# Unused bf16 matmuls between TensorE's steps of the second layer norm and the router, and two PSUM banks instead of three for the turned convolution

## The diff under test

The turned convolution uses banks 0 and 1 by turns, and a new helper issues n matmuls of 128 columns on the bf16 identity into the first 128 columns of bank 2, which nobody reads. They wait for nothing and signal nothing. The tiles are turned in another order: 10 and 11 behind the first two turn_tokens, 14 behind turn_tokens(3, 3).

```diff
             def conv_out_bank(u):
-                return psum[:, u % 3, :]
+                return psum[:, u % 2, :]
...
                 def turn_conv(u):
                     b, hc = u // 2, u % 2
-                    if u >= 3:
-                        pe.wait_ge(res2, u - 2)
+                    if u >= 2:
+                        pe.wait_ge(res2, u - 1)
...
-                for u in range(12):
+                def keep_busy(n):
+
+                    for _ in range(n):
+                        mm(psum[:, 2, 0:P], identb[:], identb[:], start=True, stop=True)
+
+                for u in range(10):
                     turn_conv(u)
+                    keep_busy(12)
+                keep_busy(36)
                 turn_tokens(0, 0)
+                keep_busy(12)
                 turn_tokens(1, 1)
-                for u in range(12, 15):
+                for u in range(10, 14):
                     turn_conv(u)
+                    keep_busy(12)
                 logits(0)
                 turn_tokens(2, 2)
+                keep_busy(12)
                 logits(1)
                 turn_logits(0)
                 turn_tokens(3, 3)
+                keep_busy(12)
+                turn_conv(14)
                 turn_conv(15)
+                keep_busy(24)
                 for c in range(2, NA):
                     logits(c)
+                    keep_busy(12)
                     turn_logits(c - 1)
                     if c + 2 < NA:
                         turn_tokens(c + 2, c + 2)
+                        keep_busy(12)
```

## What the kernel has to compute

```python
x = _layernorm(x + _L0_attn_ref(x, w_qkv, w_proj))             # causal attention, ternary weights
x = _layernorm(x + _L0_xattn_ref(ctx, ctx, x, ssm_kernel, D, 8))  # long convolution of k*v, times q
x = _layernorm(x + _L0_ffn_ref(x, router_w, wg, wu, wd, sg, su, sd))

# _L0_ffn_ref, cut:
gates = jax.nn.softmax(xf @ router_w.T, axis=-1)               # 8 experts
topv, topi = lax.top_k(gates, 2)
masked = zeros.at[rows, topi].set(topv); masked /= masked.sum(-1) + EPS
routed = sum over e of (_silu(xf @ wg_e) * (xf @ wu_e) @ wd_e) * masked[:, e]
shared = _silu(xf @ sg) * (xf @ su) @ sd
```

## Where the time went without the edit

| | |
|---|---|
| median of 3 runs | 1190.51 us (1173.55 to 1190.64) |
| profiled execution | 1185.97 us, span 1183.9 us |
| PE busy | 1033.9 us (87%) |
| DVE busy | 768.8 us (65%) |
| ACT busy | 487.4 us (41%) |
| mean granted TensorE clock | 0.924 |

### Its profile

The page is one execution under the profiler, slowest core; times in us unless marked ns, Lnnn a source line. Parts: engine busy times, 40 slices in busy tenths (PEclk is TensorE's granted clock), DMA queues, the critical chain, the costliest instruction groups (busy, mean ns, idle before and its releaser), DMA issues.

```text
span 1183.9 us, 20200 instructions
## 1 busy us (share of the span) xinstructions
PE 1033.9 (87%) x7064; PEld 892.2 (75%) x7064; DVE 768.8 (65%) x1614; ACT 487.4 (41%) x776; POOL 282.5 (24%) x417
## 2 busy tenths in 40 slices
PE   1489869889886799999558999999999999999995
PEld 1367647666665677777445999999999999999994
DVE  6756646666765579999871533566666666665666
ACT  1435554456454300000252221466565655654322
POOL 1411011011121167777530073000000000003432
PEclk9869887889898799999875999999999999999998
DMA  7441993343130012122400063477777777664433
GB/s 286 89 90 31 327 291 111 65 90 77 24 78 2 19 46 56 56 54 54 146 1 1 1 264 131 153 222 239 239 237 223 249 243 240 209 200 146 137 123 107
DMA packets 98965, 158.51 MB, mean 134 GB/s; under 512 B 7032, under 2 KB 55288, under 8 KB 98912
## 3 DMA queue, kind: packets, MB, share of 16 engines
q1 hardware_dynamic: 93792, 141.02, 40.1%
q0 software_dynamic: 5120, 16.78, 4.3%
HBM read 99.89 MB, written 36.78 MB: 115 GB/s over the span
## 4 chain that ended last, share of the span: by engine, by line
PE 46%; DVE 4%; issue 1%; ACT 1%; POOLq 0%; ACTq 0%
PE psum L1821 27%; PE psum L1840 13%; PE psum L1752 2%; PE psum L1776 2%; PE psum L1744 1%; DVE stats L1515 1%; DVE xs L1512 1%; PE psum L1785 1%; PE psum L1733 0%; DVE got L1644 0%; DVE xs L1649 0%; DVE n L1528 0%; DVE ve L1521 0%; DVE xl L1606 0%; ACT xs L1421 0%
## 5 line engine op out<-in xcount | busy, mean ns | idle before, releaser
L1038 PE MATMUL psum<-kv,toep 128*128 128x288 f32 x640 | 155.6, 406 | 0.8 <-ACT cT L936 0.8
L1038 PEld LDWEIGHTS psum<-kv,toep 128*128 128x128 f32 x640 | 121.4, 190 | 34.7 <-ACT cT L936 1.0
L1821 PE MATMUL psum<-xh,wh_g 128*128 128x256 f32 (+1 forms) x468 | 134.2, 287 | 0.0
L1821 PE MATMUL psum<-xl,wh_u 128*128 128x256 f32 (+1 forms) x468 | 131.8, 282 | 0.0
L1821 PE MATMUL psum<-xl,wh_g 128*128 128x256 f32 (+1 forms) x468 | 131.5, 281 | 0.0
L1821 PE MATMUL psum<-xh,wl_u 128*128 128x256 f32 (+1 forms) x468 | 131.4, 281 | 0.0
L1821 PE MATMUL psum<-xh,wh_u 128*128 128x256 f32 (+1 forms) x468 | 131.3, 281 | 0.0
L1821 PE MATMUL psum<-xh,wl_g 128*128 128x256 f32 (+1 forms) x468 | 131.0, 280 | 0.0
L1367 POOL DMA_INDIRECT got<-yg,slot_i x32 | 32.0, 999 | 404.4 <-DMA yg<-yout 361.4
L1431 ACT ACTIVATE hh<-hr 128x256 fp32r<-128x256 f32 (+1 forms) x117 | 49.0, 419 | 149.3 <-DVE hr L1615 149.3
L1615 DVE TENSOR_TENSOR hr<-sil,psum 128x256 f32<-128x256 f32 (+1 forms) x117 | 48.7, 416 | 75.2 <-ACT sil L1427 75.2
(11 more groups left out here) (249 smaller groups left out, 2502.1 us busy)
## 6 DMA issues: line engine op xcount, KB each, us to landing
stg_g<-in_wg SPq DMA_DIRECT2D x23, 704.0 KB, 4.4
stg_u<-in_wu SPq DMA_DIRECT2D x23, 704.0 KB, 4.4
xg<-zero SPq DMA_DIRECT2D x1, 11776.0 KB, 34.3
stg_d<-in_wd SPq DMA_DIRECT2D x23, 512.0 KB, 4.1
xrow<-xg SPq DMA_DIRECT2D x23, 512.0 KB, 5.4
yg<-yout SPq DMA_DIRECT2D x23, 512.0 KB, 5.0
toep<-krow SPq DMA_DIRECT2D x32, 256.0 KB, 3.1
qst<-hi SPq DMA_DIRECT2D x48, 128.0 KB, 2.5
```

What stands on the lines that cost most here:

```text
L1038: ins = mm(psum[:, 4 * e + lb, :].rearrange("p (b n) -> p b n", n=YROW)[:, :, 0:PAIRN], toep[e][:, d], kv[e][:, mb * B:(mb + 1) * B, :], s ...
L1821: ins = mm(psum[0:w, f, i * J:(i + 1) * J], ww[j.wp][i][:, k, f0:f0 + w], xx[j.xe][:, k, :], start=(k == 0 and ww is wh and xx is xh), sto ...
```

## A guess before measuring

VectorE was taken to bound the stage up to the first logits, TensorE at lower clock the chain from the third chunk. 8.5 us lost less 5.5 back made 3 us slower: 1193 us, 8 in 10 between 1178 and 1206.

## On the chip

Change in run time: +0.8%.

| | before | after |
|---|---|---|
| median (20 runs each) | 1182.75 us (1170.8 to 1204.64) | 1189.72 us (1182.73 to 1205.2) |
| ratio, 95% interval | | 1.008 [1.0049, 1.0111] |
| profiled execution | 1185.97 us | 1189.72 us |
| span of it | 1183.9 us | 1188.0 us |
| PE busy | 1033.9 us (87%) | 1046.1 us (88%) |

The kernel became 0.8% slower, 6 to 13 us, although TensorE was granted more clock. The ratios in this document leave out the runs that took over 1.5% more than the fastest run of the same kernel (here 5 of 20 before and 2 of 20 after), while the medians are of all runs and differ by 7.0 us. The median of before over 20 runs lies 8 us under that of the first three runs.

What follows compares the result with a forecast made beforehand.

Steps and rivals of the forecast that it cites:

- The fillers about double the time per tile at the start, and the fourth addition ends 3 us later: First tiles, turned at 0.85 us each at low clock: with fillers the cadence about doubles; fourth addition about 3 us later.
- Two banks cost the second group 0.7 us: Second group of tiles and additions before the first logits: using two banks costs some 0.7 us.
- Tiles 10 and 11 behind the token transposes cost 5 us: Four additions that ran back to back: tiles 10 and 11 wait for sixteen token transposes, 5 us more.
- Tile 14's new place is hidden: First half of the stage: tile 14's later turning is hidden behind GpSimd's weight split.
- 24 fillers don't bridge the idle stretch; the third chunk starts slow: TensorE's nine idle microseconds from 606: 24 fillers don't bridge them; third chunk starts slow, its fillers cost 1.3 us.
- The rest runs at full clock and 5.5 us come back: Chunks 3 to 7: if fillers hold the clock, about 10.5 us saved, less five fillers of 0.8; net about 5.5.
- That before always runs the loop at half clock: From the third chunk on, TensorE at lower clock: 2.72 us for twelve logit matmuls that took 1.57 at full clock.
- the counterweight: Second half of the stage: the fillers' full clock gives about 5.5 us back against 8.5 us lost before the first logits.
- The strongest other case named: Whole stage: fillers also lift the clock early, first half slips only 3 us, second half saves 10: 1183 us.
- The other case named: Whole stage: if the clock stays low, the fillers cost 8 us more and the time is 1206.

## Afterwards

### Why the prediction was right on the time, and where its steps missed

**The main cause of the slowdown is the first half of the stage, up to the third chunk's logits: it took 49.1 us after and 40.2 before, 8.9 us more, and the second half gives back less than that.** In the first half VectorE's additions and statistics follow one another almost without slack, so what makes a tile late is paid nearly in full. By the traces the 8.9 us are 3.1 from the unused matmuls (the fillers) behind the first tiles, 4.1 in the third group of additions, which waited for tiles 10 and 11, 1.6 from a clock that fell within the first logits, and 0.1 in the second group. Putting the old position of tiles 10 and 11 back, with all fillers kept, shortened the part up to the first logits from 29.7 to 25.8 us, 3.4 of it in the third group, and the next part from 19.4 to 17.8, and brought the kernel to 1.0026 of before [0.9979, 1.0073], from 1.008 [1.0049, 1.0111]. Taking all fillers out instead, with the two banks and the new order kept, made the kernel slower still, 1.0172 of before [1.01, 1.0243]. So the new order is the larger part of the loss, some 5 us, and the fillers behind the first tiles the smaller, some 3.

The prediction went step by step:

- *The fillers about double the time per tile at the start, and the fourth addition ends 3 us later.* It ended 4.9 us into the stage before and 8.0 after: 3.1. The first tiles followed one another in 2.13 us where they had taken 0.85; three sets of fillers at half clock would have made 3.8 us, but the clock rose within the third set (0.95 us) and the fourth tile took 0.46. The prediction had no such rise here, so part of this hit is luck. Twelve fillers took 1.28 us at half clock and 0.67 to 0.69 at full clock, priced at 1.35 and 0.8 from half the columns of the logits.
- *Two banks cost the second group 0.7 us.* It took 0.1 longer. VectorE did wait 0.42 us for its last tile there, but a small operation ahead of the group, which took 0.77 us before and ended within 0.03 us of a GpSimd subtraction, now ran at another moment and took 0.17. With no fillers and the clock low this group did take 0.7 us longer.
- *Tiles 10 and 11 behind the token transposes cost 5 us.* The third group took 4.1 us longer in the trace after, and 3.4 of them went when the order alone was undone. With all fillers out and the order kept this group was 5.3 us longer than before, as the transposes ran at half clock. So the fillers made the new order cheaper: the 5 us were sized on transposes that ran mostly at half clock.
- *Tile 14's new place is hidden.* VectorE did wait 7.4 us for tiles 14 and 15, but the later operation that ends with GpSimd's weight split released the chain as before. The middle part grew by 1.6 us for another reason, which the prediction did not have: TensorE stood idle for 2.97 us ahead of the first logits, and the clock fell to half in the middle of them, so that these and the next transposes took 2.32 and 1.72 us where they had taken 1.57 and 0.89. This goes with the new order as well: with tiles 10 and 11 turned first the idle stretch was 0.55 us, the clock held, and the part took 17.8 us as before.
- *24 fillers don't bridge the idle stretch; the third chunk starts slow.* Right: TensorE idled for 7.9 us and the twelve logits took 2.73 us.
- *The rest runs at full clock and 5.5 us come back.* Against the first trace of before it was 3.9; 1.1 of the 1.6 us that are missing is that the third chunk's turned logits and tokens also ran slow (0.95 and 1.91 us where they had taken 0.68 and 1.04).
- *That before always runs the loop at half clock* was taken from one trace and never said as an assumption; it is the step that failed. Traced three times, the unchanged kernel took 34.2, 24.4 and 36.0 us for this loop. With the fillers it took 30.3, 28.4 and 28.5 us in three kernels. Against the 34.2 and 36.0 us the fillers gain 4 to 8 us, against the 24.4 us they lose 4 to 6. Their gain over the mixture is small: with fillers in this loop alone the stage was 3.2 us under the mean of the three traces of before, and the kernel took 0.9985 of before [0.9941, 1.0029], which does not tell it from none.

Put together, the stage of before is 74.4, 64.6 or 76.3 us in the three traces, 71.8 on the mean, and 79.4 after: 7.6 us, which lies in the 6 to 13 us that the timed runs show. The pair of traces alone gave 5.0. The 7.6 us rest on three traces of before and one of after, so how often before runs the loop at half clock is known only roughly.

So the forecast of 1193 us and a slightly slower kernel came out at 1189.72 us partly through two misses against each other: it stood on a median of three runs that was 8 us above that of twenty, and it put the slowdown at 3 us where the timed runs show 6 to 13. The nearness of the number is in good part luck. The direction rested on the right mechanism in the first half, and the counterweight was sized on a single execution. The strongest other case named, a first half that slips by only 3 us and a saving of 10, did not occur; 3.4 us is what the first part slips when tiles 10 and 11 come first. The other case named, a clock that stays low and 1206 us, may have: two of the twenty runs took 1204.59 and 1205.2 us at a mean granted clock of 0.922 and 0.919, where the others had 0.930 to 0.944. Neither was traced.

### What to carry to other kernels

Where another engine's chain bounds a stretch, fillers and a new order on TensorE are not free: look for the consumer that has no slack, and put the work it waits for ahead of the work it doesn't. Fillers belong where TensorE waits anyway: behind the loop's token transposes they added nothing to the trace, behind the logits they cost 4.1 us over six rounds. And before a gain is read from a stretch at half clock, trace the unchanged kernel more than once: the same instructions took 24.4 and 36.0 us here.

### What the runs showed of the hardware

The granted clock of a loop can be at either of its two levels, 1.2 and 2.4 GHz, with the same instructions. In all three traces of the kernel before TensorE waited at most 1.46 us between rounds of this loop. In the first trace the clock rose in the first round, behind its logits, fell to half again within the logits of the second, behind a wait of 1.46 us, and stayed there until the loop's last microsecond. In the second trace it rose at the same place and stayed at full to the end, with waits of the same 1.46 us. In the third it did not rise in the loop. Two windows and one row of the first trace:

```profile
619.00:621.00 2.00, 0.88 (x8) 0.64 (x6) 0.03 (x1) 1.09 (x2) 0.00 (x0) 1.00 0.00 0
628.00:635.00 7.00, 5.54 (x25) 3.90 (x26) 1.26 (x3) 3.90 (x6) 0.00 (x0) 0.50 0.00 0
```

```profile
627.95 0.37 PE L1776 MATMUL psum<-xh,rth 128*8 128x256 f32 x1 [1.46 <-ACT lgt L1414]
```

In all three executions the loop began at half clock after TensorE had stood idle for about 10 us. What decides it was not isolated here. The Trainium skill, page "TensorE: Matmul & The Clock Gate", section "What's actually happening", calls the time until the clock rises run-variable. The three traces agree that it varies; the third shows that it may not rise in the loop at all.

Back-to-back bf16 matmuls of 128 columns on an unchanged weight started every 107 ns at half clock (1.28 us for twelve) and every 56 ns at full clock (0.67 us). The same page of the Trainium skill gives 106.7 and 55.6 ns in its section "Wait — 56ns, not 53.3ns?". The trace agrees, although each filler here also has a weight load.

The profile's rows for a single filler say 219 ns at full clock; its price in a queue is a quarter of that. Such a price is read from the chain of waits or from the distance of the starts, not from the mean of one.
